# Set-up loads in another order, and maxima of two heads in one VectorE instruction over neighbouring PSUM banks

## The diff under test

Where the ring has seven banks, the maxima of heads a = 0 and 1 become one reduce over two neighbouring banks, and the ring's table picks such neighbours. The biases of queries and keys go to the head of ScalarE's queue, layer 1's and the other small loads move to step 2 on SyncE. The loads of the feed-forward weights, the reduces over them, GpSimd's constants, the second half of the first values, and the layer norm and transpose of the feed-forward move by a step or some slots. A store becomes two halves. Cut:

```diff
@@ half_at, the tail's norm and transpose, the order of the norms
-            if r is not None and s == slots[half_]:
+            if r is not None and s == (2 if (first, r) == (VAL, 0) else slots[half_]):
-        r = ffn_at(t, F_TURN, -1)       # stage_at, turn("f"), averages("f")
+        r = ffn_at(t, F_TURN, -2)
-                    r = ffn_at(t, F_STATS, -2)
+                    r = ffn_at(t, F_STATS, -3)
-                  + [(TAIL - 2 + r - B, ("f", r)) for r in range(B, RUNS)])
+                  + [(TAIL - 3 + r - B, ("f", r)) for r in range(B, RUNS)])
@@ turn_tables
-                    at = min(range(RING_TAIL if t >= TAIL else RING if narrow(t) else RING_WIDE), key=lambda i: empty_at[i])
+                    ring = RING_TAIL if t >= TAIL else RING if narrow(t) else RING_WIDE
+                    if key[0] == "s" and not narrow(t) and key[-1] % 2 == 0:
+                        at = min(range(ring - 1), key=lambda i: max(empty_at[i:i + 2]))
+                    elif key[0] == "s" and not narrow(t):
+                        at = at + 1
+                    else:
+                        at = min(range(ring), key=lambda i: empty_at[i])
-                    drained[eng][key] = len(drained[eng])
+                    second = key[0] == "s" and not narrow(t) and key[-1] % 2 == 1
+                    drained[eng][key] = count[eng] - 1 if second else count[eng]
+                    count[eng] += 0 if second else 1
@@ sync
+            def load_small():
+                for l in range(2):
+                    sp.dma_start(b1[:, l, :], ins["b1"][l].rearrange("(m p) -> p m", p=P),
+                                 allow_slow_non_contiguous=True).then_inc(b1_in, 16)
+                sp.dma_start(bqk[:, 1, 0:4:2], ins["bq"][1]...).then_inc(bqk_in[1], 16)
+                sp.dma_start(bqk[:, 1, 1:4:2], ins["bk"][1]...).then_inc(bqk_in[1], 16)
+                sp.dma_start(rwraw[:, :, :], ins["rw"].rearrange("(k p) c -> p k c", p=P)).then_inc(rw_in, 16)
+                sp.dma_start(rb[:, :], ins["rb"].rearrange("(p o) -> p o", o=1)).then_inc(rw_in, 16)
-            def store(r):
-                sp.wait_ge(yout, 2 * (r + 1))
-                sp.dma_start(outt[:, rows_of(r):rows_of(r) + TB, :], x_sb[:, rows_of(r):rows_of(r) + TB, :]).then_inc(stored, 16)
+            def store(r, half_):
+                rows = slice(rows_of(r) + 2 * half_, rows_of(r) + 2 * half_ + 2)
+                sp.wait_ge(yout, 2 * r + half_ + 1)
+                sp.dma_start(outt[:, rows, :], x_sb[:, rows, :]).then_inc(stored, 16)
             load_b2(0)
-            (the loads of b1, rw and rb stood here)
-                if t in W_AT:
-                    load_w(W_AT.index(t))
                 if t == 2:
                     load_wq(1)
+                    load_small()
                 r = at_step(t, PROJ - 1)
                 if r is not None and r > 0:
                     load_c(r)
+                if t - 1 in W_AT:
+                    load_w(W_AT.index(t - 1))
@@ scalar
+            act.dma_start(bqk[:, 0, 1:4:2], ins["bk"][0]...).then_inc(bqk_in[0], 16)
+            act.dma_start(bqk[:, 0, 0:4:2], ins["bq"][0]...).then_inc(bqk_in[0], 16)
             act.dma_start(wk[:, :, :], ins["wk"][0].rearrange("(k p) c -> p k c", p=P)).then_inc(wk_in, 16)
             act.dma_start(cT[:, :, :], ctxT[:, :, 0:S]).then_inc(c_in, 16)
-            (the four loads of bqk stood here)
@@ vector
+            def pair_maxima(g, qt, pair):
+                dve.wait_ge(qfilled, QF["s", g, qt, pair, 1] + 1)
+                if qt == 0 and pair == 0 and g >= 2:
+                    dve.wait_ge(kfilled, KF["m", g - 2] + 1)
+                c, bank = pair * TB + qt, BANK["s", g, qt, pair, 0]
+                dve.tensor_reduce(nmax[:, g % 2, :].rearrange("p (a c) -> p a c", a=2)[:, :, c], ps[:, bank:bank + 2, :],
+                                  AX_X, ALU.max).then_inc(qdrained, 1)
-                        if 1 <= t - W_AT[l] <= 4 and s in (3, 7):
-                            weight_maxima(l, 2 * (t - W_AT[l] - 1) + s // 4)
+                        j = 3 * (t - W_AT[l] - 2) + s // 3
+                        if 2 <= t - W_AT[l] <= 4 and s in (1, 3, 7) and j < 8:
+                            weight_maxima(l, j)
@@ gpsimd
-                    if t == TURN and s == 0:
+                    if t == PROJ and s == 2:
                         constants_third()
                         value_ones(0)
```

More of the change, by code:

```diff
@@ L220, in turn_tables @@
         filled, drained = {"act": {}, "dve": {}}, {"act": {}, "dve": {}}
-        bank, before, last, late = {}, {}, {}, []
+        bank, before, last, late, count = {}, {}, {}, [], {"act": 0, "dve": 0}
         empty_at = [-1000.0 + i for i in range(RING_WIDE)]
@@ L355, in merged @@
         ps_t = ps[:, :, :].rearrange("p r (t d) -> p r t d", t=2)
-        wq_in, wk_in, wv_in, wo_in, bqk_in = sem("wq_in"), sem("wk_in"), sem("wv_in"), sem("wo_in"), sem("bqk_in")
+        wq_in, wk_in, wv_in, wo_in, bqk_in = sem("wq_in"), sem("wk_in"), sem("wv_in"), sem("wo_in"), [sem("bqk_in0"), sem("bqk_in1")]
         bv_in, bo_in, b2_in, b1_in, rw_in, m_in = sem("bv_in"), sem("bo_in"), sem("b2_in"), sem("b1_in"), sem("rw_in"), sem("m_in")
@@ L475, in rows_in @@
                                  img[n % 2].rearrange("k (t a) r c -> a r (k t) c", a=2)[a]).then_inc(stk[n % 2], 16)
+            def load_small():
+                for l in range(2):
+                    sp.dma_start(b1[:, l, :], ins["b1"][l].rearrange("(m p) -> p m", p=P),
+                                 allow_slow_non_contiguous=True).then_inc(b1_in, 16)
+                sp.dma_start(bqk[:, 1, 0:4:2], ins["bq"][1].rearrange("(m p) -> p m", p=P),
+                             allow_slow_non_contiguous=True).then_inc(bqk_in[1], 16)
+                sp.dma_start(bqk[:, 1, 1:4:2], ins["bk"][1].rearrange("(m p) -> p m", p=P),
+                             allow_slow_non_contiguous=True).then_inc(bqk_in[1], 16)
+                sp.dma_start(rwraw[:, :, :], ins["rw"].rearrange("(k p) c -> p k c", p=P)).then_inc(rw_in, 16)
+                sp.dma_start(rb[:, :], ins["rb"].rearrange("(p o) -> p o", o=1)).then_inc(rw_in, 16)
             def first_keys_in():
@@ L510, in _ @@
             load_b2(0)
[L511 to L515, removed]
             for t in range(T_FIRST + 1, T_LAST + 1):
@@ L523, in _ @@
                     turn("a", r)
-                r = ffn_at(t, F_TURN, -1)
+                r = ffn_at(t, F_TURN, -2)
                 if r is not None and r >= B:
@@ L574, in _ @@
                     if r is not None and r >= B:
-                        store(r)
-            sp.wait_ge(stored, 16 * B)
+                        store(r, 0)
+                        store(r, 1)
+            sp.wait_ge(stored, 32 * B)
         @block.tensor
@@ L855, in projected @@
                 need(act, qlo, u, u)
+                if (r, m, kind) == (B, 0, 0):
+                    act.wait_ge(bqk_in[1], 32)
                 bias = bqk[:, layer_of(r), 2 * m + kind:2 * m + kind + 1]
@@ L912, in penalty_rows @@
                 act.copy(penT[0:NB, r % 2, :], ps[:, BANK["n", r], :].bitcast(BF16)[0:NB, 0:S]).then_inc(kdrained, 1)
+            act.dma_start(bqk[:, 0, 1:4:2], ins["bk"][0].rearrange("(m p) -> p m", p=P),
+                          allow_slow_non_contiguous=True).then_inc(bqk_in[0], 16)
+            act.dma_start(bqk[:, 0, 0:4:2], ins["bq"][0].rearrange("(m p) -> p m", p=P),
+                          allow_slow_non_contiguous=True).then_inc(bqk_in[0], 16)
             act.dma_start(wk[:, :, :], ins["wk"][0].rearrange("(k p) c -> p k c", p=P)).then_inc(wk_in, 16)
             act.dma_start(cT[:, :, :], ctxT[:, :, 0:S]).then_inc(c_in, 16)
[L916 to L920, removed]
             act.wait_ge(setup_g, 1)
             act.activation(warm[:, :], half[:, :], ACT.Exp).then_inc(warmed, 1)
-            act.wait_ge(bqk_in, 16 * 4)
+            act.wait_ge(bqk_in[0], 32)
             for t in range(T_FIRST, T_LAST + 1):
@@ L1129, in _ @@
                     if g is not None:
-                        for a in range(2):
-                            maxima(g, s // 2, s % 2, a)
+                        if not narrow(t):
+                            pair_maxima(g, s // 2, s % 2)
+                        else:
+                            for a in range(2):
+                                maxima(g, s // 2, s % 2, a)
                     at = half_at(t, s - 1, VAL, V_SLOTS)
```

## The program it belongs to

```python
def attention(x, c, mask):            # per head: 512 x 512 scores
    s = (LN(x) @ wq.T + bq) @ (c @ wk.T + bk).T / sqrt(16)
    s = where(mask == 0, -1e9, s)     # layer 0 only
    return x + softmax(s) @ (c @ wv.T + bv) @ wo.T + bo
def ffn0(x):                          # router: best 4 of 16 blocks
    on = top_k(softmax(LN(x) @ router_w.T + router_b), 4)
    return x + relu(where(on, LN(x) @ w1.T + b1, 0)) @ w2.T + b2
def ffn1(x):
    return x + gelu(LN(x) @ w1 + b1) @ w2 + b2
out = ffn1(attention(ffn0(attention(x, c, mask)), c, None))
```

## Where the time went without the edit

| window (us) | PE busy | DVE busy | ACT busy | granted TensorE clock |
|---|---|---|---|---|
| 0 to 20 | 9.58 | 10.53 | 3.84 | 1.00 |
| 20 to 40 | 9.71 | 10.12 | 1.38 | 0.71 |
| 40 to 60 | 16.57 | 16.47 | 1.35 | 0.59 |
| 60 to 80 | 19.25 | 16.06 | 14.76 | 0.85 |
| 80 to 100 | 17.88 | 18.10 | 14.22 | 1.00 |
| 300 to 600 | 288.10 | 189.92 | 174.39 | 1.00 |
| 900 to 1150 | 230.16 | 182.75 | 179.94 | 0.99 |
| 1250 to 1300 | 44.08 | 20.63 | 24.03 | 0.98 |

### Profiler output for the unedited kernel

The page is one execution under the profiler, slowest core; times in us unless marked ns, Lnnn a source line. Parts: engine busy times, 40 slices in busy tenths (PEclk is TensorE's granted clock), DMA queues, the critical chain, the costliest instruction groups (busy, mean ns, idle before and its releaser), DMA issues. The chain is left out here.

```text
span 1299.8 us, 21945 instructions
## 1 busy us (share of the span) xinstructions
PE 1204.0 (93%) x7442; PEld 473.9 (36%) x7491; DVE 865.3 (67%) x1651; ACT 777.3 (60%) x1429; POOL 659.9 (51%) x745
## 2 busy tenths in 40 slices
PE   4899989999999999999999999999999998899998
PEld 1222223333333333333334333322232222466665
DVE  4888867767566665756657565678788787345453
ACT  1176756655656556555565655667767678655554
POOL 7626974646555465564545543357562310554450
PEclk8699989999999999999999999999999999999999
DMA  6653456342434425333352432536445351122121
GB/s 175 162 123 105 123 124 171 111 108 74 112 72 97 107 64 122 83 95 91 81 124 54 117 69 77 113 88 140 111 120 135 90 127 55 51 51 65 34 69 45
DMA packets 167761, 127.84 MB, mean 98 GB/s; under 512 B 83936, under 2 KB 146144, under 8 KB 167648
## 3 DMA queue, kind: packets, MB, share of 16 engines
q1 hardware_dynamic: 154752, 108.58, 35.0%
q10 hardware_dynamic: 12896, 17.84, 4.3%
HBM read 63.21 MB, written 46.66 MB: 85 GB/s over the span
## 5 line engine op out<-in xcount | busy, mean ns | idle before, releaser
L968 DVE TENSOR_REDUCE nmax<-ps 128x1 bf16<-128x512 f32 x1024 | 651.6, 686 | 309.8 <-PE ps L604 307.8
L838 ACT ACTIVATE probs<-ps 128x512 f32<-128x512 f32 x1024 | 550.8, 596 | 394.2 <-PE ps L619 393.3
L633 PE MATMUL ps_o<-probs,v_sb 128*32 128x512 f32 x2048 | 275.0, 607 | 10.2 <-ACT oraw L868 5.8
L604 PE MATMUL ps<-stack 48*128 48x512 f16 x1024 | 221.2, 387 | 17.9 <-DMA stack<-img 8.7
L619 PE MATMUL ps<-stack 49*128 49x512 f16 x1024 | 205.6, 388 | 21.6 <-ACT probs L838 9.1
L747 PE MATMUL ps<-w,hT 128*128 128x256 f16 x1536 | 206.8, 274 | 4.8 <-DVE x_sb L1023 4.8
L729 PE MATMUL ps<-xfT,w 128*128 128x512 f16 x768 | 188.9, 383 | 7.3 <-DMA xfT<-xh 3.9
L619 PEld LDWEIGHTS ps<-stack 49*128 49x128 f16 x1024 | 50.0, 93 | 334.7 <-issue 131.2
L747 PEld LDWEIGHTS ps<-w,hT 128*128 128x128 f16 x1536 | 136.7, 98 | 88.7 <-issue 58.0
L1015 DVE SCALAR_TENSOR_TENSOR hT<-h,up,hT 128x512 f16<-128x512 f32 x64 | 65.3, 1021 | 91.8 <-ACT hT L899 91.8
L1308 POOL CAST hT<-h 128x512 f16<-128x512 f32 x64 | 39.1, 611 | 145.2 <-ACT h L891 145.2
(11 more groups left out here) (113 smaller groups left out, 1068.9 us busy)
## 6 DMA issues: line engine op xcount, KB each, us to landing
img<-qhl SPq DMA_DIRECT2D x192, 128.0 KB
stack<-img SPq DMA_DIRECT2D x62, 384.0 KB, 5.9
oscr<-oraw ACTq DMA_DIRECT2D x64, 256.0 KB, 3.2
rbc<-rscr SPq DMA_DIRECT2D x32, 256.0 KB
num<-oscr SPq DMA_DIRECT2D x32, 256.0 KB
cT<-in_ctx SPq DMA_DIRECT2D x15, 512.0 KB, 3.7
x_sb<-in_x SPq DMA_DIRECT2D x8, 512.0 KB, 4.6
out<-x_sb SPq DMA_DIRECT2D x8, 512.0 KB, 3.8
```

Of the source, the lines that this page charges most:

```text
L604: last = pe.matmul(out_ap, stack[rows, q, qt * P:(qt + 1) * P], stack[rows, k, :], start=True, stop=not masked)
L633: last = pe.matmul(ps_o[32 * j:32 * (j + 1), :], v_sb[:, r % 2, kt * H + (g % TB) * G + j, :], probs[:, n % 3, j, :], start=(kt == 0), sto ...
L838: act.activation(probs[:, e % 3, j, :], ps[:, BANK["e", g, kt, j], :], ACT.Exp, scale=1.0 / DH**0.5).then_inc(kdrained, 1)
L968: dve.tensor_reduce(nmax[:, g % 2, c:c + 1], ps[:, BANK["s", g, qt, pair, a], :], AX_X, ALU.max).then_inc(qdrained, 1)
```

## Measured

New time over old: 1.0405, so slower.

The changed kernel takes 1354.31 us (median of 4 runs, 1350.16 to 1357.19) against 1300.56 us before; the ratio is 1.0405 with a 95% interval of 1.038 to 1.043. The profiled execution has a span of 1349.9 us.

What follows compares the result with a forecast made beforehand. The prediction took TensorE to bound the steady steps and VectorE the first two score steps; 1.5 + 1 + 2 + 3.9 + 1 = 9.4 us, less about 1.4, gave 8 us: 1292.5 us, range 1284 to 1301.

Steps and rivals of the forecast that it cites:

- may cost back a little: Steady steps after the first: pairs are worth nothing by themselves, and holding two banks together may cost slightly; no size given.
- queue effects of all kinds: Whole kernel: a deduction of about 1.4 us from the summed gains of 9.4 us.
- TensorE bounds the steady steps: Steady steps: TensorE is busy 288 us of 300, so less VectorE work pays only where VectorE sets the pace.
- its slower case: Moved small loads stall the scores of step 4, pairs hold banks in 31 wide steps at 0.3 us each: 1306 us; chance 0.08.
- The estimate of 1.15 us for a pair: VectorE's maxima: one 1024-wide reduce takes about 1.15 us against 1.20 for two single ones, near 0.07 us saved.
- The gain of 1 us in the first steps: First two score steps, where VectorE sets the pace: 16 pairs at near 0.07 us each win 1 us.
- Set-up: Before the first score steps: the key projection's wait for biases goes and the query chain shortens; 1.5 us won.
- a shorter path of the queries: Set-up: the visible gain is the 1.2 us that GpSimd's memset holds up the first query product.
- The weights a step later: Step 1: VectorE's 3.43 us wait for w2raw leaves this step; perhaps 2 us of it reach TensorE.
- The small loads, feared to stall step 4: Step 2, SyncE's queue: their issue of 5.89 + 3.12 us ahead of the next run's rows could stall step 4's scores.
- The tail: End of the kernel: transposing the first tail block a step earlier removes TensorE's 3.9 us wait; the halved store gives about 1 us.
- the halved last store: End of the kernel: the last store in two halves gives about 1 us of its 3.8 us landing.

## Review

### Why the prediction was wrong

**The main cause: what taking two banks together costs the ring of PSUM.** Two neighbouring banks are asked for in the 31 wide steps (0 to 11 and 45 to 63), where seven banks serve as a ring for the scores. The forecast said that outside the first steps pairs are worth nothing and "may cost back a little", allowed 1.4 us for queue effects of all kinds, and put 1292.5 us. They cost 56.7 us: with the maxima put back to one bank at a time, and all else of the change left, the kernel took 1297.6 us, and with the pairs 1354.3. The new instruction is not at fault; two things that it asks for are. A table that takes neighbouring banks costs 26.4 us by itself (1324.0 us with single maxima and that table). Giving back the first bank only with the second costs 13.5 us by itself (1311.1 us with the old table). Both, still with single maxima, took 1354.4 us, all of the loss. Changing one number of the table, so that a pair counts as empty later, brought the kernel with pairs to 1313.2 us.

The step that failed is the cost of holding two banks together, put at "a little" on the ground that "TensorE bounds the steady steps". That TensorE hardly waited for VectorE's maxima there held for banks handed out singly and each given back 0.69 us after its reduce began. After the change the matmul that writes the query-major scores waits 36.2 us for pairs of maxima over the span, up to 1.5 us at once; before, its waits for maxima came to 4.4. The Trainium skill says in "Perfetto Trace Analysis", section "Matmuls", that independent groups of matmuls should rotate through different banks, so that reading one out overlaps the next group's matmuls; the waits here agree. The forecast did name this risk in its slower case, at 0.3 us for each of the 31 wide steps, 9 us in all, and gave a slower kernel a chance of 0.08. It measured 56.7/31 = 1.8 us a step, six times as much.

**What the forecast had nothing of: the clock.** Without the pairs TensorE is busy 1203.0 us, with them 1225.4, for the same matmuls. At 96 to 98 us it is busy 0.61 of 2 us, waiting for a pair; from 98 the granted clock is at its lower level, 1.2 GHz, for over 13 us, and eight matmuls with the values take 1.93 us in place of 1.07. These 22 us are a part of the 56.7. They fit by their size what the two causes together cost beyond their sum, 16.8 us: either alone adds 7.7 us or less to the busy time, both with single maxima 26.8, and while the clock is at its lower level for 10 to 17 us with neither or one (from 71 to 1290 us), it is so for 51.2 us with both. The Trainium skill describes in "TensorE: Matmul & The Clock Gate", section "A second HAM failure mode: psum-queue depth-cycling", a kernel whose small idle times between groups of matmuls, as it cycles through PSUM, make the clock go back and forth between its levels; the trace agrees, with a granted clock of 0.50 at 98 to 110 us and 0.51 at 1062 to 1064 us.

**The price of a pair was right, its gain too small to show.** The estimate of 1.15 us for a pair came out at 1.14 back to back, against 1.20 for two singles. The 0.07 us a pair of the forecast is 0.05 by its own two numbers, and 35 to 60 ns by the trace. The gain of 1 us in the first steps does not show: the first maxima row comes 1.2 and 2.4 us later than before in the two kernels with pairs, and 1.4 to 2.8 in the four with the rest of the change and single maxima. VectorE is busier by singles, 865.2 us against 861.2, and that decided nothing.

**Set-up went the other way.** 1.5 us was to be won, from the bias wait and a shorter path of the queries. The wait for the biases did go. But they now come first on ScalarE's queue, which moves nothing else until about 7.4 us, and the context behind them lands at 12.54 us, 3.2 us later than before. The result of the first key product is taken at 16.36 us, not 15.05, and the first maxima row comes 1.2 us later. The forecast had not asked what would wait behind the biases.

**The weights a step later: the wait moved.** 2 us was to be won in step 1. Without the pairs the lag (how much later than before a step's maxima row comes) falls by 3.0 us there, from 2.7 us at the first row to -0.25 at the second. But it is 4.7 us at group 14 (there is one group a step). VectorE's wait of 3.4 us for the second weights (w2raw) in step 1 is 2.1 us in that run, and a new one of 3.2 us stands at 250 us, for layer 1's weights; there TensorE waits 1.7 us for the maxima that come late, and the lag rises by 2.0. All six kernels with the moved loads have this second wait, of 3.0 to 3.4 us. What each other moved load costs was not separated. The small loads, feared to stall step 4, did not: at that maxima row the lag without pairs is 1.4 us, less than the 2.0 of the row before.

**The tail was right in kind and larger.** 3.9 us for the transpose a step earlier and 1 us for the halved last store were forecast; without the pairs the lag falls from 5.2 us at the last maxima row to -1.6 at the end, 6.8 us, and TensorE's wait for the transpose is gone. What the store and the transpose gave each was not separated.

Set-up, loads and tail together were forecast to win 1.5 + 2 + 3.9 + 1 = 8.4 us. The kernel without pairs took 1297.6 us, 2.1 us under the kernel before run beside it (1299.78) and 2.9 under the 1300.56 of the result: a ratio of 0.9977. So without the pairs the forecast of 8 us would have been too large as well.

**What stays open.** Why the table of neighbours costs just 26.4 us was not derived. In 860 to 1150 us TensorE waits 8.3 us for the maxima with that table alone, while it falls behind by more than twice as much from group 44 to 63 (19.8 us); and of the 7.7 us of busy time, the 6.9 us more at the lower clock are, by the estimate of half the speed, under half. Counting the fills between a pair's release and the next use of its bank depends on where the count is cut: by the tables of the kernels, of some 490 such distances in the wide steps 231 are 5 fills or less with the old table and joint release, and 192 with the table of neighbours and joint release, although the first kernel is 43 us faster; 4 fills or less are 53 and 107. That the lower clock is all of the 16.8 us is argued from sizes; no run held the clock.

### What to carry to other kernels

An instruction over two PSUM banks saves a little time on VectorE (35 to 60 ns a pair here), but it takes both banks for the longer time and binds the choice of banks, which cost 56.7 us here. Ask first whether the matmul engine runs ahead on exactly those banks, and judge the change by its waits for them, not by VectorE's busy time. If pairs are wanted, the table that hands out banks has to know when a pair is really empty: one number in it was worth 41 us. A wait of TensorE costs more than its length where the clock falls with it, so judge a new wait by busy time and granted clock together.

### What was not expected of the hardware

Two losses, 26.4 us by a table that takes neighbouring banks and 13.5 us by giving both back together, came to 56.7 us together: TensorE's 7442 matmuls took 1203.0 us with neither, 1210.7 and 1203.6 with one, 1229.8 with both. Two loads of 256 biases each went to the head of a queue, and the 512 KB of context behind them landed 3.2 us later (12.54 us, not 9.31).
